# Four-layer decoder: the second layer's summary products in pieces, its scores in two parts, its second norm fused, its dummy products respaced

**Trace summary.** How to read it: one execution, slowest core, us unless ns; L and a number is a source line. 1 busy time by engine, 2 the same in 40 slices (tenths; PEclk the granted TensorE clock), 3 DMA queues, 4 the chain that set the end, 5 groups by cost and what they waited for, 6 DMA issues and landing times. The chain is left out here.

```text
span 533.2 us, 7754 instructions; the slowest of 8 cores (525.1 to 533.2 us)
## 1 busy us (share of the span) xinstructions
PE 455.5 (85%) x2952; PEld 292.4 (55%) x2952; DVE 328.3 (62%) x733; ACT 259.8 (49%) x433; POOL 64.4 (12%) x59
## 2 busy tenths in 40 slices
PE   0988699499999999887757689979999889999985
PEld 0353245144444697343434434748679667887763
DVE  4989999999977355176778836733651237441023
ACT  1736579065785677639388304303874011560110
POOL 0425300470000000000202100012111000000000
PEclk9999799699999989797769789979999999999999
DMA  8752000000210492641973069969999299650000
GB/s 247 271 200 116 3 5 1 1 7 1 87 76 0 156 321 79 239 159 31 319 231 136 23 156 315 317 133 156 274 242 171 69 323 342 218 222 1 1 0 17
DMA packets 13277, 75.53 MB, mean 142 GB/s; under 512 B 4549, under 2 KB 5533, under 8 KB 8088
## 3 DMA queue, kind: packets, MB, share of 16 engines
q1 hardware_dynamic: 11704, 67.58, 39.1%
q0 software_dynamic: 1120, 7.34, 7.5%
q10 hardware_dynamic: 416, 0.12, 0.1%
HBM read 74.60 MB, written 0.43 MB: 141 GB/s over the span
## 5 line engine op out<-in xcount | busy, mean ns | idle before, releaser
L857 PE MATMUL psum<-weights,l0f_ident 128*128 128x512 bf16 x225 | 56.0, 399 | 12.3 <-DVE weights L685 12.3
L685 DVE TENSOR_SCALAR weights<-weights 128x1024 bf16<-128x1024 bf16 (+1 forms) x115 | 50.1, 499 | 2.6 <-PE psum L857 2.1
L963 ACT ACTIVATE l0f_signs<-weights,l0f_threshold 128x1024 bf16<-128x1024 bf16 (+1 forms) x45 | 45.6, 1100 | 0.3 <-PE psum L850 0.3
L857 PEld LDWEIGHTS psum<-weights,l0f_ident 128*128 128x128 bf16 x225 | 22.6, 102 | 42.2 <-DVE weights L685 15.6
L963 ACT ACTIVATE weights<-weights,l0f_threshold 128x1024 bf16<-128x1024 bf16 x40 | 42.5, 1149 | 3.1 <-POOL weights L621 3.1
L170 PE MATMUL psum<-late,ident 112*112 112x448 bf16 x112 | 28.5, 415 | 14.2 <-DVE x_rows L1275 9.5
L621 POOL TENSOR_TENSOR weights<-weights,l0f_rscale 128x1024 bf16<-128x1024 bf16 (+1 forms) x16 | 33.9, 2142 | 30.9 <-DVE l0f_rscale L708 30.9
L850 PE MATMUL psum<-l0f_signs,l0f_half_step 128*128 128x512 bf16 x85 | 22.6, 407 | 13.7 <-ACT l0f_signs L963 13.6
L117 POOL TENSOR_TENSOR row_rstd<-row_rstd,const_mhalf 112x1 f32<-112x1 f32 x12 | 6.6, 549 | 228.1 <-DVE row_rstd L125 228.1
L616 ACT COPY weights<-psum 128x512 bf16<-128x512 bf16 x33 | 25.9, 849 | 11.5 <-PE psum L605 11.4
L170 PEld LDWEIGHTS psum<-late,ident 112*112 112x112 bf16 x112 | 16.7, 153 | 24.6 <-DVE x_rows L1275 10.0
(11 more groups left out here) (483 smaller groups left out, 930.2 us busy)
## 6 DMA issues: line engine op xcount, KB each, us to landing
weights<-in_l2f_factors POOLq DMA_DIRECT2D x14, 512.0 KB, 8.0
weights<-in_l1f_gate SPq DMA_DIRECT2D x1, 4096.0 KB, 13.9
weights<-in_l1f_up SPq DMA_DIRECT2D x2, 2048.0 KB, 10.3
weights<-in_l1f_down SPq DMA_DIRECT2D x2, 2048.0 KB, 15.0
weights<-in_l2x_wo SPq DMA_DIRECT2D x1, 4096.0 KB, 30.4
weights<-in_l3a_wo SPq DMA_DIRECT2D x1, 4096.0 KB, 23.8
weights<-in_l0a_w SPq DMA_DIRECT2D x1, 3104.0 KB, 16.7
weights<-in_l3a_wqu SPq DMA_DIRECT2D x1, 3072.0 KB, 13.4
```

The costliest lines, as they stand in the source:

```text
L685: dve.tensor_scalar(step[made % SLOTS][:, 0:width_of(q)].rearrange("p (k e) -> p k e", e=BLOCK), raw_blocks[:, blocks_of(q), :], least[k], ...
L857: ins = pe.matmul(code_sum[q % 2][:, c:c + 512], ident16[:], step[made % SLOTS][:, c:c + 512], start=False, stop=last)
L963: act.activation(sign[made % SIGN_SLOTS][:, 0:width_of(q)], raw_blocks[:, blocks_of(q), :].rearrange("p k e -> p (k e)"), ACT.Sign, bias=t ...
```

**Old kernel.**

| | before |
|---|---|
| median of 3 executions | 541.5 us (540.98 to 541.8) |
| profiled execution, device time | 535.05 us |
| its span | 533.2 us |
| busy: PE, DVE, ACT, POOL | 455.5, 328.3, 259.8, 64.4 us |
| first layer's row statistics done | 213.95 us |
| first instructions of the second layer's block | 216.7 us |
| key product's end, then the scores' start | 229.3, 233.5 us |
| quantized rows ready, their turn on TensorE | 278.1, 280.9 us |
| gate products (16, at full clock) | 3.63 us |

**Computes.**

```python
x = x + differential_attention(layernorm(x), Wq, Wk, Wv, Wo, bo, lq1, lk1, lq2, lk2)   # heads attend over heads, row by row
# cross-attention: one decayed sum over the context, the same for every row
mem = decayed_sum(ctx) ; y = layernorm(x) + (mem @ W_in + b_in) @ W_out + b_out
x = x + layernorm(y) * gamma + beta
# feed-forward with ternary weights: w -> clip(round(w / mean|w|), -1, 1), rows quantized to 8 bits
x = x + bit_linear(rms_norm(silu(bit_linear(h, w_gate)) * bit_linear(h, w_up)), w_down),  h = layernorm(x)
```

**Patch.** The first layer keeps its memory vector unspread, and no longer multiplies it: the product with W_in is made in three pieces, before the turn of the rows, before the query product and after the scores; the product with W_out comes after the heads. The score products stand in two parts with the value products around the first. The cross-attention's norm is written with fused operations, one addition goes to GpSimd, and the first trim of the up weights moves into the feed-forward. Roundings and sums on ScalarE change their order, and the dummies are placed anew.

```diff
--- first layer's feed-forward
-                act.copy(memT[:], bank[7][:, MEM:MEM + DC].unsqueeze(2).broadcast_to([P, DC, S])).then_inc(s["memT"], 1)
+                act.copy(g.l1_mem[:], bank[7][:, MEM:MEM + DC]).then_inc(s["memT"], 1)
...
-            pe.wait_ge(g.weight_in["l1x_win"], 16)
-            pe.wait_ge(s["b_in"], 16)
-            rows_matmul(pe, g.l1_mid_rows, memT, win, last=False)
-            pe.matmul(g.l1_mid_rows, wsum, g.l0_b_in, start=False, stop=True)
+            keep_clock(pe, g, bank[0], 8)

--- l1_attn, vector
+        shifts(dve, link, 0)
         dve.wait_ge(s["proj"], 3)
         dve.transpose(vT.rearrange("p t v -> p v t"),
                       V.rearrange("p (h v) -> p v h", h=H).unsqueeze(2).broadcast_to([P, VD, 2, H])).then_inc(s["squares"], 1)
-
-        shifts(dve, link, 0)
         shifts(dve, link, 1)
...
+        ternary.means(dve, 1)
         ternary.trims(dve, 0, [2, 3])
-        ternary.means(dve, 1)

--- l1_attn, tensor
+        next(summary)
         pe.wait_ge(s["xn"], 1)
         turn_rows(pe, g, xn, bank[0], s["xn_turned"])
...
+        next(summary)
         pe.wait_ge(g.weight_in["l1a_w"], 32)
...
         ternary.totals(pe, 0)
-        pe.wait_ge(g.l1a_values_in, 16)
-        rows_matmul(pe, V, xnT, w[:, :, 2 * D:3 * D]).then_inc(s["proj"], 1)
-        next(summary)
...
+        values(range(0, 2))
+        pe.wait_ge(s["squares"], 2)
+        scores(0)
+        pe.wait_ge(g.l1a_values_in, 16)
+        values(range(2, DC)).then_inc(s["proj"], 1)
+        scores(1)
         next(summary)
+        pe.wait_ge(s["bo_in"], 16)
+        pe.wait_ge(s["shifted"], 2)
+        for n, cols in enumerate(HALVES):
+            pe.matmul(Y[n][0:S, cols], g.ones[0:1, 0:S], bo[:, cols], start=True, stop=False)
...
         ins.then_inc(s["heads"], 1)
-        pe.wait_ge(s["bo_in"], 16)
-        for n, cols in enumerate(HALVES):
-            pe.matmul(Y[n][0:S, cols], g.ones[0:1, 0:S], bo[:, cols], start=True, stop=False)
+        next(summary)
         ternary.totals(pe, 1)
-        keep_clock(pe, g, bank[7], 14)

--- l1_attn, scalar
         ternary.abs_sums(act, 0, [1, 2, 3])
+        ternary.rounds(act, 0, [0])
+        exps(act, 0)
+        ternary.rounds(act, 0, [1])
         next(summary)
-        ternary.rounds(act, 0, [0])
+        exps(act, 1)
         next(summary)
-        ternary.rounds(act, 0, [1])
-        exps(act, 0)
-        exps(act, 1)
...
-        ternary.abs_sums(act, 2, [0, 1])
-        ternary.rounds(act, 1, range(4))
+        ternary.rounds(act, 1, [0, 1])
+        ternary.abs_sums(act, 2, range(4))

--- l1_summary, tensor
+        def rows(chunks):
+            for c in chunks:
+                pe.matmul(ROWS, g.l1_mem[:, c:c + 1].broadcast_to([P, S]), win[:, c, :], start=c == 0, stop=False)
+        pe.wait_ge(g.weight_in["l1x_win"], 16)
+        rows(range(0, 2))
+        yield
+        rows(range(2, 3))
+        yield
+        rows(range(3, DC))
+        pe.wait_ge(s["b_in"], 16)
+        pe.matmul(ROWS, g.l1_decay[:, 2:3].broadcast_to([1, S]), b_in, start=False, stop=True).then_inc(s["rows"], 1)
         pe.wait_ge(s["mid"], 1)
         turn_rows(pe, g, mid, TURNED, s["mid_turned"])

--- l1_xattn, vector
-        norm_rows(dve, g, 0, y, s["xn"])
-        dve.wait_ge(s["xn"], 1)
         dve.wait_ge(summary_sems["spread"], 1)
-        link(dve.tensor_tensor(y, y, g.l1_spread[0:S, :], ALU.add))
+        link(dve.scalar_tensor_tensor(y, x, g.rstd[:, 0, :], g.l1_spread[0:S, :], ALU.mult, ALU.add))
         ln_stats(dve, link, y, st2, s["var2"])
-        ternary.trims(dve, 1, [0])
+        dve.wait_ge(s["scale_in"], 32)
+        dve.scalar_tensor_tensor(y, y, st2[:, 6:7], gamma, ALU.subtract, ALU.mult).then_inc(s["y"], 1)
+        dve.wait_ge(s["y"], 1)
         dve.wait_ge(s["rstd2"], 1)
-        ln_apply(dve, y, y, st2, s["y"])
-        dve.wait_ge(s["y"], 1)
-        dve.wait_ge(s["scale_in"], 32)
-        link(dve.tensor_tensor(y, y, gamma, ALU.mult))
-        link(dve.tensor_tensor(x, x, beta, ALU.add))
-        dve.tensor_tensor(x, x, y, ALU.add).then_inc(s["x_done"], 1)
+        dve.wait_ge(s["shifted"], 1)
+        dve.scalar_tensor_tensor(x, y, st2[:, 8:9], shifted, ALU.mult, ALU.add).then_inc(s["x_done"], 1)

--- l1_xattn, gpsimd
+        pool.wait_ge(s["scale_in"], 32)
+        pool.tensor_tensor(shifted, g.x[:, 0, :], beta, ALU.add).then_inc(s["shifted"], 1)

--- l1_ffn, vector
-        norm_rows(dve, g, 0, xn, s["xn"])
+        dve.tensor_scalar(xn, g.x[:, 0, :], g.mv[:, 0, 0:1], None, ALU.subtract).then_inc(s["xn"], 1)
...
-        ternary.trims(dve, 1, [1, 2, 3])
+        ternary.trims(dve, 1, range(4))

--- l1_ffn, tensor
+        keep_clock(pe, g, bank[7], 10)
+        pe.wait_ge(xattn_sems["var2"], 1)
+        keep_clock(pe, g, bank[7], 6)
         pe.wait_ge(xattn_sems["x_done"], 1)
-        keep_clock(pe, g, bank[7], 14)
+        keep_clock(pe, g, bank[7], 6)
         pe.wait_ge(s["xn"], 1)
-        keep_clock(pe, g, bank[7], 10)
+        keep_clock(pe, g, bank[7], 3)
         ternary.totals(pe, 2)

--- l1_ffn, scalar
+        ternary.rounds(act, 1, [2])
         act.wait_ge(s["q_turned"], 1)
         act.copy(qT.rearrange("p c t -> p (c t)"), bank[0][:].bitcast(BF16)[:, 0:DC * S]).then_inc(s["qT"], 1)
+        ternary.rounds(act, 1, [3])
```

More of the change, by code:

```diff
@@ L208, in l0_attn @@
     g.l0_sems = {f"attn_{k}": v for k, v in s.items()}
-    g.l0_b_in, g.l0_wsum = sig[0:1, :], h2[0:1, 0:2, :].rearrange("p h v -> p (h v)")[:, 0:S]
     bank = g.bank
@@ L565, in l0_ffn @@
     xn, rest = g.l0_xn, g.l0_xnT
-    powers, decay, wsum = g.l0_powers, g.l1_decay, g.l0_wsum
+    powers, decay = g.l0_powers, g.l1_decay
     back, wcol = L.sb("back", [KC, NKC]), L.sb("wcol", [KC, NKC])
-    win, memT = g.weight["l1x_win"], rest
     COL, BACK, MEM = 0, 8, 16
@@ L578, in l0_ffn @@
                "taken turned moved var rstd xn xn_turned x_first x_parts up gate hidden y x_done dve_link consts "
-               "b_in decay_exp powers weights_col back turned_back weights weighed memT")
+               "decay_exp powers weights_col back turned_back weights weighed memT")
     g.l0_mean_in = s["mean_in"]
@@ L652, in _ @@
             load(sp, g, d, "l1x_win", "l1x_wout")
-            sp.wait_ge(g.l0_sems["attn_h_out"], 1)
-            sp.dma_start(g.l0_b_in, d["l1x_b_in"]).then_inc(s["b_in"], 16)
             sp.wait_ge(s["step_used"], CHUNKS * len(DVE_STEPS))
@@ L750, in summary_powers @@
                 link(dve.tensor_reduce(decay[:, 2:3], powers, AXX, ALU.add))
-                link(dve.tensor_scalar(wsum, g.ones[0:1, 0:S], decay[:, 2:3], 1.0 / SC, ALU.mult, ALU.mult))
+                link(dve.tensor_scalar(decay[:, 2:3], decay[:, 2:3], 1.0 / SC, None, ALU.mult))
             attention = attentions()
@@ L1144, in tensor, with values, scores @@
         ternary.totals(pe, 0)
-        pe.wait_ge(g.l1a_values_in, 16)
-        rows_matmul(pe, V, xnT, w[:, :, 2 * D:3 * D]).then_inc(s["proj"], 1)
-        next(summary)
[L1149 to L1152, removed]
+        def values(chunks):
+            for c in chunks:
+                ins = pe.matmul(V, xnT[:, c, :], w[:, c, 2 * D:3 * D], start=c == 0, stop=c == DC - 1)
+            return ins
+        def scores(n):
+            for t in PARTS[n]:
+                at = t - PARTS[n].start
                 for b in range(BLOCKS):
@@ L1214, in l1_summary @@
     L = Layer(g, ctx, "l1s", brief=True)
-    wout, b_out = g.weight["l1x_wout"], g.l1_prod[0:1, 3072:3584]
+    win, wout = g.weight["l1x_win"], g.weight["l1x_wout"]
+    b_out, b_in = (g.l1_prod[0:1, at:at + D] for at in (3072, 3584))
     mid, midT = g.l1_mid, g.l1_midT
-    s = L.sems("b_out mid mid_turned midT spread")
+    s = L.sems("b_in b_out rows mid mid_turned midT spread")
     g.l1_sems.update({f"summary_{key}": val for key, val in s.items()})
     bank = g.l1_spread = g.bank[4]
-    TURNED = g.bank[7]
+    ROWS, TURNED = g.bank[6][0:S, :], g.bank[7]
     def sync(sp):
+        sp.dma_start(b_in, d["l1x_b_in"]).then_inc(s["b_in"], 16)
         sp.dma_start(b_out, d["l1x_b_out"]).then_inc(s["b_out"], 16)
     def tensor(pe):
+        def rows(chunks):
+            for c in chunks:
+                pe.matmul(ROWS, g.l1_mem[:, c:c + 1].broadcast_to([P, S]), win[:, c, :], start=c == 0, stop=False)
[7 more added lines that the diff above has]
+        pe.matmul(ROWS, g.l1_decay[:, 2:3].broadcast_to([1, S]), b_in, start=False, stop=True).then_inc(s["rows"], 1)
         pe.wait_ge(s["mid"], 1)
@@ L1236, in scalar @@
     def scalar(act):
-        act.copy(mid, g.l1_mid_rows).then_inc(s["mid"], 1)
+        act.wait_ge(s["rows"], 1)
+        act.copy(mid, ROWS).then_inc(s["mid"], 1)
         yield
@@ L1248, in l1_xattn @@
     L = Layer(g, ctx, "l1x", brief=True)
-    y, (gamma, beta) = g.l1_prod[0:S, 0:D], (g.l1_pool_prod[0][0:S, n * D:(n + 1) * D] for n in range(2))
```

(16 more changed lines are left out.)

**After the run.** The edit saved 1.2% of the run time.

The changed kernel takes 534.17 us (median of 4, 530.75 to 535.34), where the kernel before takes 541.24 us (4 executions): a ratio of 0.9881, with a 95% interval of 0.984 to 0.9922. Its profiled execution took 534.19 us, close to its median, while the profiled execution of before (535.05 us) was shorter than any of its timed ones. So the two spans, 532.4 and 533.2 us, must not be subtracted; the stages are compared instead, as means over all cores' timelines.

A forecast was written before the change was run, and what follows sets the result against it. TensorE was taken to set the pace up to the heads, then the down-weight load, then a VectorE chain. Heads 8 to 9 us sooner, less later losses, left gated products about 6.8 us sooner, kept afterwards: 534.7 us, range 531 to 538.

The forecast's parts named there:

- The second layer starts 2.5 us sooner as the memory product leaves the first layer's end.: Second layer's start: memory product and bias, ending at 216.5 us, held it; row statistics were done at 214.0.
- The clock stays up through query and key products, worth 3 us.: Second layer, 220 to 224 us: product pieces fill the wait for normalized rows, keeping up the clock; about 3 us.
- The idle stretches inside the tiny products go away.: Scores and heads on TensorE: value products fill 2.2 us idle; head products, idle 2.5 us, no longer follow the summary.
- The heads are done 8 to 9 us sooner.: End of the second layer's head products: 8 to 9 us sooner, despite VectorE working almost without gaps.
- The down load takes 24 us and moves by what the heads gain.: Behind the heads: load issued at 250.4 us, second-half sums 24 us later; moves 8.5 us, totals wait near 270 us.
- The fused norm takes 4 us out of VectorE's chain, and doesn't pay in full.: Cross-attention norm: about 4 us off VectorE's chain, 2 us of it a moved trim; full payment doubted.
- Half speed on the gate products costs 2.5 us, as only three dummies run in the gap.: Gate products: quantized rows wait some 5 us for totals, the clock falls, and half speed costs about 2.5 us.
- the fifth trim: Feed-forward, VectorE: prediction said a fourth trim stands before the last up products, giving no size.
- Gated products 6.8 us sooner, and later stages keep it.: Gated products, at 289.0 us before: begin about 6.8 us sooner; later stages keep that, same work releasing their loads.

The follow-up runs named there:

- second trace: The changed kernel run again with nothing altered, beside the kernel before on another set's chip; the one execution that counts took 525.75 us.

**Why the prediction came out right, though several of its steps did not.**

The kernel was forecast at 534.7 us and measured 534.17 us. The closeness is in good part luck. Two large steps were wrong in opposite directions and cancelled: the heads came 2.1 us sooner, not 8 to 9; and from the heads to the gated products, where a loss of 1 to 2 us was forecast, the change gained 3.6 us, as a wait that the forecast had taken for a load was work in ScalarE's queue. Besides, the medians lie 7.1 us apart, while the stages moved by 4 to 6 us.

- **The second layer starts 2.5 us sooner as the memory product leaves the first layer's end.** Right: 216.73 to 214.44 us on the slowest cores, 3.1 us in the mean of all, of which 0.4 us came from ahead of the change. But it gained nothing at the heads. With the product and its bias put back at the end of the first layer's block, and everything else changed, the heads ended at the same 247.2 us. The pieces had become some 4 us of half-speed products between the scores and the heads.
- **The clock stays up through query and key products, worth 3 us.** The granted clock was 1.00 (2.4 GHz) between 216 and 224 us, where it had been 0.61; the sixteen products took 7.23 us instead of 9.34, so it gave 2.1 us. It then fell to 0.50 (1.2 GHz) near 234 us, behind an idle stretch of 2.46 us and two sets of tiny products, and stayed there to 251.7 us; the kernel before had a mean of 0.85 between 234 and 250 us.
- **The idle stretches inside the tiny products go away.** Wrong. TensorE still stood still for 2.46 us in the scores, again behind the 181st tiny product (112 and 69, with four value products between), as in the kernel before, and for 1.51 us in the heads.
- **The heads are done 8 to 9 us sooner.** Wrong: 2.1 us. The three points above are why. What was gained there comes from the order of the work ahead of the heads, scores, values and summary above all: with everything ahead of the heads as before, the heads ended 2.9 us later than with only the product put back. Which part of that order does it was not run.
- **The down load takes 24 us and moves by what the heads gain.** Wrong, and the step that mattered most. The 24 us are the time from the load's issue to ScalarE's third sum of absolute values over the down weights; the second half of the load had landed 17.9 us after its issue, 4.5 us before that sum (slowest core). What held the third sum was ScalarE itself: four roundings of the up weights, 8.04 us, stood between the second sum and the third, which began 11.95 us after the first on all eight cores. The change put two of them into the wait for the load and two behind the sums. The third sum then came 6.4 us sooner, with the load issued 2.1 us sooner and landed 2.3 us sooner. With ScalarE's order alone undone the distance was 11.95 us again, and the gated products began 1.3 to 2.3 us later. The Trainium skill ("PSUM — Partial Sum Buffer", Engine vs sequencer instructions) calls ScalarE's queue strictly first in, first out; the trace agrees, with the 8.04 us of roundings between the sums.
- **The fused norm takes 4 us out of VectorE's chain, and doesn't pay in full.** Right: from the output addition to the next norm it took 7.6 us instead of 11.9 in the mean of the cores. With the old norm alone put back, the gated products (gate times up, VectorE) were no later, to within the scatter of about 1 us. The rows were waiting for the totals anyway (2.3 us in the mean, up to 6.0 us on one core), and the old norm holds a trim of 1.9 us which otherwise stands behind the totals.
- **Half speed on the gate products costs 2.5 us, as only three dummies run in the gap.** The gate products took 5.49 us instead of 3.63. But the chain behind the totals of the down weights was VectorE's. In the kernel before, the gated products began 8.29 to 8.30 us after the totals on all eight cores, with four trims of about 1.9 us between and no wait for TensorE. In the changed kernel five trims stood there, and VectorE waited 0.65 us for TensorE in the mean (0.35 us on the slowest core). From turn to gated products 8.2 us became 10.8: 1.9 us of it is the fifth trim, which the prediction named without a price, and the half-speed products cost 1 us at most, in place of 2.5. With one trim fewer, as in the kernel with the old norm, it was 9.2 us, and there VectorE waited 1.0 us for TensorE in the mean.
- **Gated products 6.8 us sooner, and later stages keep it.** 5.7 us (5.2 counted from the first layer's norm, 4.2 in a second trace), and 5.0 us at the third layer's second norm.

The main cause of the measured gain: the totals of the down weights and, right behind them, the turned rows, on which VectorE's trims and the gate products wait, come 8.6 and 8.3 us sooner. In the kernel before three things ended close together there: the quantized rows at 278.1 us, the down sums at some 278 us (a third sum at 273.8 and two of 2.1 us each), and 24 dummies, behind which the totals came at 280.1 us and the turn at 280.2. The change moved all three. ScalarE's new order by itself doesn't do it: alone in the kernel before, it brought the third sum 3.8 us sooner and the gated products 0.4 us. That the dummies alone would bring up to 2.1 us is argued from the gap between 278.1 and 280.2, not run. Of the 4 to 5 us at the gated products, 1.5 to 2.5 come from what was changed ahead of the heads (undone together, it cost that much), and 1.3 to 2.3 from ScalarE's order behind them, once the dummies no longer hold the turn. That the fused norm is needed for this, as it keeps the rows out of the way, is argued, not shown: undone by itself it cost nothing. Between the 4 to 5 us at this stage and the 7 us between the medians lies the scatter of the slowest of eight cores: the interval of the ratio reaches from 4.2 to 8.7 us.

**What to carry to other kernels.**

A long gap between a load's issue and the first work on it is not the load's time until the consuming engine's own timeline has been read over that gap: a constant distance (11.95 us on eight cores) is work in its queue, for transfers scatter (where the load itself set it, the distance was 5.4 to 8.3 us). Where several inputs of one step come due together, find them all, dummies among them, and move them together. A product moved "into a wait" must be costed at both ends: here it left a stretch before a barrier and landed in one that had become critical, at half the clock.

**What the hardware showed that was not expected.**

TensorE stops inside long runs of tiny products, with nothing to wait for. It did so on every core of all eight traces behind the 181st or 185th score product, whether value products stood between or not, for 1.0 to 4.2 us, and in seven of the traces behind the 198th or 200th head product, for 0.9 to 2.5 us. Around each stop the core's instruction queue moved one packet of 0.02 MB, and TensorE went on 1.2 to 1.6 us after the end of that packet, however long it had stood still. That it was waiting for instructions fits this closely; no run varied it. The Trainium skill ("Runtime: NRT & Kernel Launch", Instruction fetch mechanics) says that the sequencer streams instructions in blocks by its own DMA queue, at a cost "mostly hidden". Behind products of 10 ns each it was not hidden: 2.46 us in the changed kernel. Work of the usual length just ahead, half of the values, did not help. With the memory product back in the first layer's block the stop in the heads was gone on all eight cores: there TensorE waited 1.0 us for VectorE's shares behind the 112th product, and the packet moved about then.

In one execution, the changed kernel's first trace, all eight cores had stretches at a granted clock of 0.81, mostly from near 43, 223 and 435 us after their start, each 3.7 to 15.1 us long, together 24 to 41 us; it is neither of the two usual levels. The stretch behind the fourth layer's first norm, which holds the third of them, took 62.6 to 63.3 us there, and 60.8 us on every core of the other seven traces. In the other seven traces no core had one, but for two cores of the changed kernel's second trace. The Trainium skill ("TensorE: Matmul & The Clock Gate", Seeing it yourself) tells of a limit on a die's current that grants 13/16 of the clock, 81.2%; by that page this would be it, and the 0.81 agrees.
